# A two-layer block on eight cores: three statistics waits of the first product become one

### Which function is being tuned?

```python
def attn(x, W_q, W_k, W_v, W_g, W_o, log_decay):      # x: (32, 2048, 1024)
    Q, K, V = x @ W_q.T, x @ W_k.T, x @ W_v.T
    ...                                                # chunks of 32 tokens, mask = decay ** distance
    S = jnp.einsum('bncd,bnkd->bnck', Qc, Kc) * mask
    O = jnp.einsum('bnck,bnkd->bncd', S, Vc).reshape(B, T, D)
    return jax.nn.sigmoid(x @ W_g.T) * O @ W_o.T + x

def ffn(x, W1, b1, W2, b2):                            # 1024 -> 4096 -> 1024, ternary weights
    h = jnp.einsum('bsd,fd->bsf', x, ternary(W1)) + b1
    h = jax.nn.gelu(h, approximate=False)
    return jnp.einsum('bsf,df->bsd', h, ternary(W2)) + b2

x = x + attn(layernorm(x), ...)
x = x + ffn(layernorm(x), ...)
```

### Which lines change?

In `f1`, the product P = 5 waited for three semaphores of the statistics (mean, mean square, variance) in every group. Now it waits for the variance alone, in the first group of the first block and in the ninth group of every block but the last. In `fstats`, the waits for the mean, the mean square and t11 go, and those for the variance and t12 stay.

```diff
@@ fstats
                 if n >= 1:
-                    e.wait_ge(s_mean, n)
-                    e.wait_ge(s_fmsq, n)
                     e.wait_ge(s_fvar, n)
                 else:
                     e.wait_ge(s_cen, nsub - 1)
                     e.wait_ge(s_var, nsub - 1)
                 if j >= 1 and t == 0:
                     e.wait_ge(s_d12, (j - 1) * NQ + 8)
-                    e.wait_ge(s_d11, (j - 1) * NQ + 8)
@@ f1, P == 5
                     if g >= 1:
                         e.wait_ge(s_d12, g)
 
-                    st = 2 * (b + 1) if n < 8 else min(2 * (b + 2), 2 * nblk)
-                    e.wait_ge(s_mean, st)
-                    e.wait_ge(s_fmsq, st)
-                    e.wait_ge(s_fvar, st)
+                    if n == 0 and b == 0:
+                        e.wait_ge(s_fvar, 2)
+                    elif n == 8 and b + 1 < nblk:
+                        e.wait_ge(s_fvar, 2 * (b + 2))
```

### What does the profiler show before the change?

How to read it: one execution, slowest core, us unless ns; L and a number is a source line. 1 busy time by engine, 2 the same in 40 slices (tenths; PEclk the granted TensorE clock), 3 DMA queues, 4 the chain that set the end, 5 groups by cost and what they waited for, 6 DMA issues and landing times.

```text
span 2633.1 us, 41655 instructions; the slowest of 8 cores (2628.2 to 2633.1 us)
## 1 busy us (share of the span) xinstructions
PE 2567.1 (97%) x12486; PEld 1163.6 (44%) x12486; DVE 1662.5 (63%) x2284; ACT 1258.9 (48%) x1811; POOL 81.6 (3%) x123
## 2 busy tenths in 40 slices
PE   5999999999999999999999999999999999999998
PEld 2444444444444444444444444444444444444443
DVE  2554456777777785757657657657657657657544
ACT  2355554544444543553553553553653643643542
POOL 1000000000000000000000000000000000000000
PEclk8999999999999999999999999999999999999999
DMA  9565544544555403224324324334324323423322
GB/s 178 128 185 184 171 150 127 162 140 140 156 156 171 132 26 120 86 80 163 109 80 155 112 87 142 112 94 140 120 93 136 125 92 130 131 86 125 111 86 92
DMA packets 108422, 329.99 MB, mean 125 GB/s; under 512 B 8626, under 2 KB 25266, under 8 KB 100018
## 3 DMA queue, kind: packets, MB, share of 16 engines
q1 hardware_dynamic: 80706, 235.06, 28.3%
q0 software_dynamic: 27504, 92.28, 13.2%
HBM read 272.78 MB, written 65.01 MB: 128 GB/s over the span
## 4 chain that ended last, share of the span: by engine, by line
PE 91%; issue 3%; DVE 2%; ACT 2%; DMA 1%; DVEq 0%; POOL 0%; ACTq 0%; POOLq 0%
PE pb L597 25%; PE pv L566 12%; PE stsq L566 9%; PE pb L524 8%; PE pb L461 8%; PE pb L496 8%; PE psm L566 8%; PE pb L472 8%; DMA prep<-wk_n 1%; PE pv L511 1%; PE pv L483 1%; PE pb L427 1%; DVE acc L1222 1%; ACT t L848 0%; DVE xop L1040 0%
## 5 line engine op out<-in xcount | busy, mean ns | idle before, releaser
L597 PE MATMUL pb<-hop,wur 128*128 128x512 bf16 x3584 | 790.3, 379 | 16.2 <-DVE acc L1222 16.2
L597 PEld LDWEIGHTS pb<-hop,wur 128*128 128x128 fp8e4 x3584 | 349.7, 98 | 444.1 <-issue 29.8
L566 PE MATMUL pv<-xop,wur 128*128 128x512 f16 x1536 | 386.2, 379 | 1.1 <-DVE t L1161 0.2
L566 PE MATMUL stsq<-xop,wur 128*128 128x512 f16 x1024 | 262.5, 378 | 2.2 <-issue 0.9
L566 PE MATMUL psm<-xop,wur 128*128 128x512 f16 x1024 | 262.6, 379 | 1.2 <-ACT t L876 1.1
L496 PE MATMUL pb<-xns,wgs 128*128 128x512 bf16 x1024 | 240.4, 380 | 0.0
L566 PEld LDWEIGHTS pv<-xop,wur 128*128 128x128 fp8e4 x1536 | 146.2, 97 | 189.1 <-issue 20.8
L461 PE MATMUL pb<-xns,wa 128*128 128x512 bf16 x1024 | 225.3, 381 | 1.8 <-ACT wa L736 0.9
L524 PE MATMUL pb<-qs,wos 128*128 128x512 bf16 x1024 | 226.4, 379 | 0.2 <-DVE qs L1118 0.2
L472 PE MATMUL pb<-wvs,xns 128*128 128x512 bf16 x1024 | 223.6, 379 | 0.0
L1184 DVE TENSOR_TENSOR hop<-hop,h 128x512 bf16<-128x512 bf16 x128 | 54.5, 426 | 219.9 <-ACT h L819 219.9
(11 more groups left out here) (126 smaller groups left out, 2907.2 us busy)
## 6 DMA issues: line engine op xcount, KB each, us to landing
wur<-wq SPq DMA_DIRECT2D x256, 448.0 KB, 3.5
stg<-wu_t SPq DMA_DIRECT2D x64, 1024.0 KB, 6.4
xf<-x_t SPq DMA_DIRECT2D x64, 512.0 KB, 5.0
out_t<-acc POOLq DMA_DIRECT2D x31, 1024.0 KB, 6.1
xmid<-xmo SPq DMA_DIRECT2D x16, 1024.0 KB, 9.8
xr<-xmid POOLq DMA_DIRECT2D x32, 512.0 KB, 5.9
wq<-wt POOLq DMA_DIRECT2D x32, 448.0 KB, 5.3
xb<-xmid POOLq DMA_DIRECT2D x7, 2048.0 KB, 21.6
```

What stands on the lines that cost most here:

```text
L566: mm = e.matmul(bank[:], w[:, OP[P], kc, :], xop[:, OP[P], kc, :], start=(P in (1, 2, 5) and kc == 0), stop=(kc == 3), skip_group_check=True)
L597: mm = e.matmul(bank[:], wur[unit_2(q, k // 4) % RING][:, OP[P], k % 4, :], hop[:, k, OP[P], :], start=(P in (1, 2, 5) and k == 0), stop=( ...
```

### What were the times without the change?

| | |
|---|---|
| median of 3 runs | 2634.17 us (2634.01 to 2636.59) |
| profiled execution, its own time | 2634.78 us |
| span of its slowest core | 2633.1 us |
| TensorE matmul busy | 2567.1 us (97%) |
| VectorE, ScalarE busy | 1662.5 us (63%), 1258.9 us (48%) |
| mean granted TensorE clock, all cores | 0.995 to 0.996 |
| share of the chain of work that ended last | PE 91%, issue 3%, DVE 2%, ACT 2%, DMA 1% |

### What happened to the run time?

Run time went down by 0.66%.

The changed kernel takes 2617.49 us (median of four runs; before 2634.59 us, median of four). The ratio of the two is 0.9934, 95% interval 0.9914 to 0.9953: 17.1 us less. Executions in which a die ran at a lower granted clock (for the changed kernel 2912.47 and 3110.6 us, at 0.82 to 0.95 against 0.996) are left out of every ratio; the medians count those among the timed runs and would be at most 0.3 us lower without them.

The account below looks back on a forecast made before the run. It took the first product's groups to be held by TensorE's order and one late release, not data volume; 15.9 us from late loads, counted as 13.5, plus under 1 us at the statistics, gave 2621 us, range 2615 to 2629.

Parts of the forecast that it names:

- 0.3 us of delay: Before the P = 5 load in `f1`: three satisfied statistics waits taken one after the other behind the t12 wait cost 0.3 us.
- 0.13 us showed on TensorE: At P = 5 in `f1`: TensorE could go on at 1554.16 but does so at 1554.29, losing 0.13 us.
- 15.9 us in the 98 late loads: First product's P = 5 loads: 98 idle 45.3 us, 0.46 each; taking off 0.30 leaves 0.16 each, 15.9 us in all.
- ScalarE's release of the group's first product: ScalarE's gelu ahead of each group's first product follows close behind and keeps a little of the gain, so 13.5 us counted.
- under 1 us for the statistics: Implied waits dropped at the statistics act seven times or so and give under 1 us.
- A slower end: Waits free, shorter program shifts late instructions: 0.17 us more in some 30 groups, 2639 us; chance of slower 0.03.

### Why was the prediction right?

**Main cause.** In every group's P = 5 product, three semaphore waits that were satisfied long ago stood behind the one wait that ends late, and TensorE took them one after another only when that one had ended. The late one is VectorE's addition to t12, which frees the PSUM bank that the P = 5 product overwrites. From its end to the product's weight load, a steady group takes 0.44 us with three waits behind it, 0.33 with two, 0.22 with one and 0.12 to 0.13 with none: 0.11 us for each. The trace holds each wait as an event-semaphore instruction, which the views leave out: before the change, the wait for t12 stands at 1553.87, 0.05 us behind the addition, the three others at 1553.97, 1554.08 and 1554.18, and the load at 1554.26. With the three waits moved ahead of the late one, and none removed, the last of them stands at 1552.25, when the addition only begins; the delay is 0.12 us and the kernel takes 2620.25 us instead of 2634.79. So it was their place that cost the time, not their number or the program's length. The Trainium skill, "Perfetto Trace Analysis", section "Identifying Dependency Chains", says that an instruction that waits on several engines may get event-semaphore instructions ahead of it for the additional conditions. The trace agrees, with 413 instructions fewer for 413 waits removed.

**The size per group.** The forecast read 0.3 us of delay, of which 0.13 us showed on TensorE because the product ahead hides the rest. Both hold: the step from the product ahead to P = 5 went from 0.99 to 0.86 us in a steady group. The hiding makes the price bend: against the changed kernel, the feed-forward part (from the first matmul of `f1` to the end, median of the cores) is 0.5 us longer with one wait back, 4.0 with two, and 15.5 with all three.

**Why nothing wins the lost time back.** The period from P = 5 to the next P = 5 was 6.20 us (1554.29 to 1560.49) and is 6.07 (1550.57 to 1556.64). The second P = 5 of each pair, before and after:

```profile
1560.49 1.02 PE L566 MATMUL stsq<-xop,wur 128*128 128x512 f16 x4
1556.64 1.03 PE L563 MATMUL stsq<-xop,wur 128*128 128x512 f16 x4
```

The period after is that of TensorE's own work, 28 matmuls at 0.216 us (6.05 us) and 0.03 us ahead of the group's first product. By the order of the waits in the kernel, a late P = 5 delays the P = 2 product behind it, by that the addition to t11, ScalarE's two gelus, two sums on VectorE and then the next addition to t12, which releases the next P = 5. So no later step makes up the 0.13 us, and it counts in nearly every group.

**The term that was mis-sized.** The forecast found 15.9 us in the 98 late loads and counted only 13.5, because ScalarE's release of the group's first product would keep some of it, and under 1 us for the statistics: 2621 us, where 2617.49 was measured, inside the range of 2615 to 2629. ScalarE's release kept only 0.3 of the 2.4 us that the forecast gave it. Added up from the starts of the matmuls on core 4, at 0.216 us for each, the gaps ahead of P = 5 fell from 15.7 to 0.3 us, while those ahead of the first product rose from 3.3 to 3.6: it cost 0.03 us per group, before and after. The gaps ahead of the statistics matmuls, 1.2 us, went as well; that part of the change alone shortened the feed-forward part by 0.9 us. Together that is 16.3 us, and the feed-forward part lost 16.4. The forecast counted nothing ahead of `f1`. There the estimate from the spans (the mean over cores and runs, less the feed-forward part) is 1027.2 and 1027.3 us in the kernel before and the one with the three waits moved ahead, which keep the waits in `fstats`, and 1025.6 to 1026.1 in the four kernels where those are dropped; no row shows why.

**What was feared.** A slower end, by late instructions falling elsewhere in the shorter program, was not seen: the late loads of the other products have the same totals as before (21.1 against 20.8 us, 17.8 against 17.6). In the kernel before, ten of the 98 late loads came 0.52 to 0.60 us behind the addition instead of 0.44. In those, one of the steps between the wait instructions took 0.19 to 0.275 us instead of 0.105; with no wait behind the late one such loads are gone. What makes a step longer is not shown.

### What carries over to other kernels?

On the engine that sets the time, order an instruction's waits so that the one which ends last stands last, and leave out those that others imply. Read the price in the trace as the time from the releasing instruction's end to the first weight load, against a place with one wait only. Then subtract what the work still running hides: here the first of the three waits removed was worth 11.5 us and the last 0.5.

### What did the runs show of the hardware?

A satisfied wait behind the last-ending one cost TensorE 0.11 us, in even steps from none to three (98 late loads idle 0.24, 0.35 and 0.46 us on average with one, two and three), while three satisfied waits ahead of it cost nothing that the trace shows (0.12 us with them, 0.12 to 0.13 without). In 72 of the 98 places before the change, the wait instructions follow one another at 0.105 us each. Whether another instruction in their place would cost the same was not tried.
